# An attention and expert kernel: PSUM banks handed out singly, maxima of several heads in one record, rotation by a swap of neighbours

## The chip, the cores and the metric

The kernel runs on one core of a Trainium2 chip. The metric is the device time of one execution in microseconds (us). TensorE (PE in the rows; PEld is its weight load), VectorE (DVE), ScalarE (ACT), GpSimd (POOL) and SyncE (SP) each take their instructions in order, and wait for each other by semaphores. A lower time is better.

## The reference, cut to what matters

```python
xn = layernorm(x)                                   # x: 8 x 512 x 128
q = (xn @ wq).reshape(8, 512, 16, 8); lat = xn @ w_down
k = (lat @ wk_up)...; v = (lat @ wv_up)...          # 16 heads of 8
q, k = rope(q), rope(k)      # x1*c - x2*s, x1*s + x2*c on neighbours
scores = q k^T / sqrt(8), masked to pages[k] <= pages[q]   # pages of 32
s = softmax(scores) v, heads joined, @ wo
logits = silu(xn @ rw1 + rb1) @ rw2 + rb2           # 8 experts, top 2
y = xn + sum over the two experts of w_e * (silu(xn @ ew1 + eb1) @ ew2 + eb2)
out = x + s * silu(y)
```

## The kernel before

The eight batches of 512 tokens go through attention one after the other, each in four head groups of four heads. The feature axis lies on the partitions: `x_col` is a batch's normalised input, transposed.

For each batch, `proj` (L563) makes q and k. The rotation needs a column and its neighbour, so TensorE makes two products: one with `wq` (or the folded k weights) and one with a copy of them in which neighbours are swapped and one of each pair is negated (prepared at L866 to L871). VectorE multiplies both at once by `turn`, the cosines and sines (L917), and `split` (L919 on) adds the two halves (L922), rounds the sum (L929) and keeps the rest (L931). SP's DMAs copy these into `q_stack` and `k_stack`, and `heads` (L933 on VectorE for groups 0 and 1, L790 on ScalarE for groups 2 and 3) masks `k_stack` into one operand `k_head` for each head.

For each batch and group, six `max` steps find every row's largest score: TensorE multiplies a tile of 128 queries with the keys of a head (L610), VectorE takes the maximum (L946). The list `MAXIMA` says which tile of queries and which heads a step has; tile 0 is computed 256 keys wide though only 128 are read. The negated maxima are transposed (L618), copied by ScalarE (L788) and put into `q_stack` by a DMA, so that the scores come out with the maximum already taken off.

Then come three stages of scores and sums. Two `scores` steps (L630, L633, L634) put transposed scores of two heads each into PSUM, ScalarE takes the exponentials of both (L807), and the `pv` step (L650) adds values and row sums of four heads into one PSUM bank `wide`. There are two such banks, which the groups take in turn. After a group's third stage VectorE copies `wide` to `o_cols` (`o_copy`, L957). A batch is closed by `out_rows` (L662, L971, L972: division by the sums), `out_cols` (L669, L812) and `project` (L676, L818, the product with `wo`).

All other results of TensorE go through a ring of six PSUM banks, handed out as three pairs: every job takes a pair, also one that fills a single bank. `take` makes TensorE wait until the pair's last user has been read, `wait_full` makes the reader wait for TensorE.

The experts' part runs beside it. Router and logits of all batches are computed early; places are counted; GpSimd scatters the rows by 64 indirect DMAs (L1129), two for each tile of 128 tokens; 39 tiles of 256 rows go through two layers in ten bursts of four tiles; GpSimd gathers two rows for each token by 64 indirect DMAs (L1142); VectorE adds them (`combine`, L1078), ScalarE takes `gate`, and VectorE forms the result (L1089, L1091). Gathers go in chunks of three, and chunk c waits for pv step 3 * AT["gather"] + c (L1136), which makes them start in batch 5.

What sets the order: `agenda` (L82) lists every step with a place, a cost and the steps that it follows; the places come from the table `AT`. `program` (L218) walks all engines by these costs, at each turn choosing among the next `LOOK` steps of an engine, and with at most `HELD` jobs waiting for one reader. The order that results is fixed: each engine issues its steps in it, whatever the real times.

Of the kernel before, what the change touches and what calls it, by code (L numbers as in the profile page):

```python
# [6 lines left out]
F32 = mybir.dt.float32  # L7
# [28 lines left out]
NBANK = 6  # L36
# [10 lines left out]
DVE_GROUPS = (0, 1)  # L47
# [5 lines left out]
BANKS = {"x_cols": 1, "proj": 2, "values": 1, "router": 1, "logits": 1, "max": 2, "scores": 2, "neg_max": 1, "out_rows": 2,  # L53
         "out_cols": 1, "project": 1, "ranks": 2, "slots_in": 2, "layer1": 2, "layer2": 2}
# [3 lines left out]
LOOK, DRIFT = 16, 0.1  # L58
HELD = {"act": 3, "dve": 2}
# [10 lines left out]
def last_chunk(b):  # L70
    return (2 * TT * b + 2 * TT - 1) // CHUNK

# [9 lines left out]
def agenda():  # L82
# [26 lines left out]
    for b in range(B):  # L109
# [16 lines left out]
        for which in range(2):  # L126
            job(first[1 + which], ("proj", b, which), 1.9, "dve", 1.24, (x_t, 0.1), (("dve", ("prep", 0, 0)), 0.1),
                *([(("pe", ("proj", b, 0)), 0)] if which else []),
                drain_after=[(("dve", ("split", b - 1, which)), 0)] if b else [(("dve", ("prep", 0, 0)), 0)])
        for which in range(2):  # L130
            add(first[3 + which], "dve", ("split", b, which), 1.85, (("dve", ("proj", b, which)), 0.05),
# [3 lines left out]
        for g in range(NG):  # L135
            at, used = w0 + g, [(pv_at(NSTEP * (b - 1) + 3 * g + 2), 0.2)] if b else []
            engine = "dve" if g in DVE_GROUPS else "act"
            add(first[5] + (g if b else 0.01 * g), "sp", ("stack", b, g), 3.8, (("dve", ("split", b, 1)), 0.1), *used)
            add(at + AT["heads"] if b or g > 1 else -1.8 + 0.02 * g, engine, ("heads", b, g), 1.9 if engine == "dve" else 2.6,
                (("sp", ("stack", b, g)), 2.0), *used, *([(("dve", ("consts", 0, 0)), 0.1)] if b == 0 else []))  # L140
            for m, (i, heads) in enumerate(MAXIMA):
                job(at + AT["max"] + AT["max_step"] * m, ("max", b, NM * g + m), len(heads) * max(2, i + 1) * P / 2200 + 0.06,
                    "dve", len(heads) * (i + 1) * P / 960 + 0.17, ((engine, ("heads", b, g)), 0.1))
# [3 lines left out]
            for j in range(3):  # L147
                n = 3 * g + j
                for half in range(2):
                    job(at + j / 3 + 0.08 * half, ("scores", b, 2 * n + half), 0.41 if j == 1 else 0.53, "act",  # L150
# [3 lines left out]
                add(at + j / 3 + AT["pv"], "pe", ("pv", b, n), (0.95, 0.75, 0.9)[j], (("act", ("scores", b, 2 * n + 1)), 0.1),  # L154
# [1039 lines left out]
```

## Time and profile before

| | us |
|---|---|
| median of 3 runs | 540.76 (538.75 to 543.68) |
| profiled execution, its own time | 539.48 |
| span of that execution | 537.7 |
| TensorE busy in it | 479.8 |
| VectorE busy in it | 385.8 |
| ScalarE busy in it | 332.8 |
| GpSimd busy in it | 136.2 |

The span runs from the first to the last instruction that the profile shows; the execution's own time has 1.8 us more around it. Busy times contain overlaps: matmuls are pipelined, and their ends are modelled, so that TensorE's share is not its share of peak. Batch 0's first scores started at 74 us; the first value sums of batches 1 to 7 started at about 124, 170, 236, 314, 387, 436 and 484 us.

### The profile page before, as it was taken

How to read it: one execution, taken by the hardware profiler on the slowest of the kernel's cores; microseconds unless marked ns; L12 is line 12 of the kernel's file. 1: busy time of each engine (PE TensorE's matmuls, PEld its weight loads, DVE VectorE, ACT ScalarE, POOL GpSimd, SP SyncE). 2: the span in 40 equal slices, each digit the busy share in tenths (PEclk: the TensorE clock that was granted, in tenths of full speed). 3: DMA queues.
4: the chain of work that ended last, by engine and by line, in shares of the span. 5: the costliest groups of instructions: out<-in, count | busy, mean ns of one | idle time of the engine just before them, and what ended most of it. 6: DMA issues, size and time to landing. Idle time of an engine off the chain costs nothing.

```text
span 537.7 us, 9046 instructions
## 1 busy us (share of the span) xinstructions
PE 479.8 (89%) x3223; PEld 320.9 (60%) x3223; DVE 385.8 (72%) x704; ACT 332.8 (62%) x504; POOL 136.2 (25%) x143
## 2 busy tenths in 40 slices
PE   2658999799999998899999999999999998899881
PEld 1345655376556655778767778767765565465441
DVE  5788688878987986355563665465769889998971
ACT  2052886366566566768759577857765754566970
POOL 3022000065777740000000000000000456776510
PEclk9967999899999999999999999999999999999897
DMA  7942226121433347565555644662122225735343
GB/s 170 309 115 84 97 55 153 49 64 50 134 82 85 101 113 202 150 186 154 164 152 142 166 110 119 173 190 58 32 59 53 61 66 147 205 86 157 100 119 93
DMA packets 64677, 64.60 MB, mean 120 GB/s; under 512 B 11097, under 2 KB 48089, under 8 KB 64121
## 3 DMA queue, kind: packets, MB, share of 16 engines
q1 hardware_dynamic: 53616, 47.89, 33.1%
q0 software_dynamic: 4096, 8.40, 5.5%
q10 hardware_dynamic: 6920, 7.74, 4.6%
q8 instruction: 26, 0.43, 0.3%
q14 instruction: 19, 0.15, 0.1%
HBM read 32.27 MB, written 21.24 MB: 100 GB/s over the span
## 4 chain that ended last, share of the span: by engine, by line
PE 56%; POOL 13%; DVE 8%; issue 7%; ACT 6%; SPq 5%; DMA 3%; ACTq 0%; POOLq 0%; DVEq 0%
PE wide L650 10%; PE ring L610 10%; PE ring L630 8%; POOL slot_rows L1129 7%; PE ring L695 6%; PE ring L705 6%; POOL pair_in L1142 5%; DVE row_max L946 4%; PE ring L569 4%; ACT probs L807 3%; PE ring L633 2%; PE ring L618 2%; PE ring L662 1%; PE ring L634 1%; PE ring L686 1%
## 5 line engine op out<-in xcount | busy, mean ns | idle before, releaser
L946 DVE TENSOR_REDUCE row_max<-ring 128x4 f32<-128x512 f32 (+2 forms) x192 | 193.9, 1042 | 67.4 <-PE ring L610 66.2
L807 ACT ACTIVATE probs<-ring 128x768 f32<-128x768 f32 (+1 forms) x192 | 163.9, 880 | 114.8 <-PE ring L634 66.7
L610 PE MATMUL ring<-k_head,q_stack 108*128 108x256 f32 (+2 forms) x512 | 124.3, 362 | 16.5 <-issue 8.4
L1142 POOL DMA_INDIRECT pair_in<-y_rows,place x64 | 62.3, 974 | 255.8 <-PE wide L650 238.4
L610 PEld LDWEIGHTS ring<-k_head,q_stack 108*128 108x128 f32 x512 | 76.8, 197 | 60.7 <-issue 22.9
L650 PE MATMUL wide<-probs,v_cols 128*32 128x512 f32 (+3 forms) x1024 | 90.0, 447 | 0.8 <-ACT probs L807 0.8
L630 PE MATMUL ring<-q_stack,k_head 128*128 128x512 f32 (+1 forms) x256 | 79.9, 412 | 5.0 <-ACT probs L807 3.7
L1129 POOL DMA_INDIRECT slot_rows<-xn,place x64 | 62.6, 978 | 79.3 <-PE wide L650 61.0
L630 PEld LDWEIGHTS ring<-q_stack,k_head 128*128 128x128 f32 x256 | 40.6, 191 | 30.0 <-issue 13.0
L798 ACT ACTIVATE k_head<-k_stack,hmask 128x512 fp32r<-128x512 f32 x64 | 40.8, 709 | 2.6 <-DMA k_stack<-roped_lo 2.6
L650 PEld LDWEIGHTS wide<-probs,v_cols 128*32 128x32 f32 x1024 | 23.8, 109 | 30.6 <-issue 18.9
L633 PE MATMUL ring<-q_stack,k_head 128*128 128x256 f32 x128 | 36.0, 304 | 1.9 <-ACT probs L807 1.3
L705 PE MATMUL ring<-area,work 128*128 128x128 f32 x312 | 36.6, 275 | 0.0
L695 PE MATMUL ring<-slots_t,area 128*128 128x256 f32 x156 | 35.9, 383 | 0.6 <-ACT slots_t L823 0.6
L705 PEld LDWEIGHTS ring<-area,work 128*128 128x128 f32 x312 | 35.7, 192 | 1.2 <-ACT work L829 1.2
L829 ACT ACTIVATE work<-ring,area 128x256 f32<-128x256 f32 x78 | 30.5, 475 | 8.0 <-PE ring L695 7.8
L940 DVE TENSOR_SCALAR k_head<-k_stack,hmask 128x512 fp32r<-128x512 f32 x64 | 26.9, 484 | 11.0 <-DMA k_stack<-roped_lo 10.7
L695 PEld LDWEIGHTS ring<-slots_t,area 128*128 128x128 f32 x156 | 29.1, 190 | 9.4 <-ACT slots_t L823 4.5
L569 PE MATMUL ring<-x_col,w_att 128*128 128x512 f32 x64 | 33.5, 651 | 0.8 <-ACT x_col L770 0.7
L633 PEld LDWEIGHTS ring<-q_stack,k_head 128*128 128x128 f32 x128 | 24.1, 188 | 16.0 <-DVE row_max L946 8.3
L634 PE MATMUL ring<-q_stack,k_head 128*128 128x256 f32 x128 | 33.1, 281 | 0.0
L725 ACT ACT_TABLE_LOAD x25 | 32.1, 1283 | 0.5
(123 smaller groups left out, 471.9 us busy)
## 6 DMA issues: line engine op xcount, KB each, us to landing
area<-w_pack SPq DMA_DIRECT2D x39, 321.0 KB, 3.0
area<-slot_rows SPq DMA_DIRECT2D x39, 128.0 KB, 3.3
y_rows<-work SPq DMA_DIRECT2D x39, 128.0 KB, 2.6
slot_rows<-pair_in ACTq DMA_DIRECT2D x4, 1024.0 KB, 5.2
k_stack<-roped_hi SPq DMA_DIRECT2D x64, 64.0 KB
q_stack<-roped_hi SPq DMA_DIRECT2D x64, 64.0 KB
k_stack<-roped_lo SPq DMA_DIRECT2D x32, 64.0 KB
q_stack<-roped_lo SPq DMA_DIRECT2D x32, 64.0 KB
```

What stands on the lines that cost most here:

```text
L569: last = mm(ps[:, term, :], w_att[:, 2 * which + term, :], x_col[:, b % 2, :], start=True, stop=True)
L610: last = mm(ps[:, at // T, at % T:at % T + width], q_stack[0:MAX0, g, i * P:(i + 1) * P], k_head[0:MAX0, GH * g + r, 0:width], start=True, ...
L630: last = mm(ps[:, r, j * P:T], k_head[:, h, j * P:(j + 1) * P], q_stack[:, g, j * P:T], start=True, stop=True)
L633: mm(ps[:, r, 0:2 * P], k_head[:, h, 3 * P:T], q_stack[:, g, 2 * P:T], start=True, stop=True)
L650: last = mm(wide[g % 2][32 * r:32 * r + 32, dst:T], v_cols[:, tile, GH * g + r, :], probs[:, n % 2, r, src:src + T - dst], start=(tile == ...
L695: last = mm(ps[:, c % 2, f * ROWS:(f + 1) * ROWS], w_ring[:, BURST * (burst % 2) + c, f * P:(f + 1) * P], slots_t[:, c * ROWS:(c + 1) * RO ...
L705: last = mm(ps[:, c % 2, a * E:(a + 1) * E], hidden[:, c, f, a * P:(a + 1) * P], w_ring[:, BURST * (burst % 2) + c, HID + f * E:HID + (f + ...
L798: activation(k_head[:, GH * g + r, :], k_stack[:, g, :], ACT.Copy, scale=hmask[:, r:r + 1]).then_inc(heads_ready[g], 1)
L807: activation(probs[:, n % 2, 2 * half:2 * half + 2, lo:T], ps[:, :, lo:T], ACT.Exp, scale=SCALE).then_inc(exp_done, 1)
L946: reduce(row_max[:, g, i, heads[0]:heads[-1] + 1], ps[:, :, 0:(i + 1) * P], AX, ALU.max).then_inc(max_done, 1)
L1129: G.indirect_dma_start(slot_rows, bass.IndirectOffsetOnAxis(ap=place[:, which, t:t + 1], axis=0), xn[:, t, :], None).then_inc(scattered, 16)
L1142: G.indirect_dma_start(pair_in[:, b % 2, which, t * E:(t + 1) * E], None, y_rows, bass.IndirectOffsetOnAxis(ap=place[:, which, at:at + 1], ...
```

## The change

It has these parts. (1) The ring has seven banks, handed out one by one; a job takes one bank or two neighbouring ones (`need`). `proj`, `ranks`, `layer2` and the maxima of tile 0 take one. (2) The seventh bank comes from the value sums: one `wide` is left, so that the first pv step of a group waits for the `o_copy` of the group just before it. (3) `o_copy` goes from VectorE to ScalarE. (4) The maxima of several heads come from one matmul record: tile 0 has one record of 4 heads by 128 keys in place of four of 256, tile 1 two records of 2 heads by 256 in place of four; tiles 2 and 3 stay. (5) The second projection is gone. VectorE reads the projection from PSUM with a STREAM_SHUFFLE that swaps neighbours, multiplies the projection by the cosines, and `split` multiplies the swapped copy, now in SBUF, by sines that carry the sign. (6) `heads` of every group are shared, two by VectorE and two by ScalarE. (7) The places, `LOOK`, `DRIFT` and `HELD` are new, among them the row statistics of all batches ahead of batch 0's constants, and the gathers three pv steps later.

```diff
-NBANK = 6
+NBANK = 7
-DVE_GROUPS = (0, 1)
+HEADS_BY = (("dve", "dve", "act", "act"),) * NG
-AT = dict(proj=(-0.34, -0.02, 0.42, 1.53, 2.06, 0.31), router=(0.29, 0.09), heads=-1.73, max=-1.46, max_step=0.06, neg=-0.78, pv=0.65,
-          stats=-0.2, route=1.97, scatter=3, burst=(11.41, 1), load=-0.07, gather=23)
+AT = dict(proj=(-1.9, -1.53, -0.34, 1.77, 2.13, -1.16), router=(0.19, 0.04), heads=-1.71, max=-1.29, max_step=0.12, neg=-1.02,
+          pv=0.73, stats=-9.37, route=2.12, scatter=3, burst=(13.14, 1.0), load=0.66, gather=24)
-HELD = {"act": 3, "dve": 2}
+HELD = {"act": 6, "dve": 4}
+O_COPY = "act"
+def need(step):
+    return 1 if step[0] == "max" and MAXIMA[step[2] % NM][0] == 0 else BANKS[step[0]]
...
-                    *([(("dve", ("o_copy", *divmod(w0 + g - 2, NG))), 0.1)] if j == 0 and w0 + g >= 2 else []))
+                    *([((O_COPY, ("o_copy", *divmod(w0 + g - 1, NG))), 0.1)] if j == 0 and w0 + g >= 1 else []))
...
+    def spot(step, t):
+        if need(step) == 1:
+            return min(((max(t, p), (banks[i ^ 1] is not None) if i < NBANK - 1 else 0, [i])
+                        for i, p in enumerate(banks) if p is not None), default=None)
+        return min(((max(t, p, q), i % 2, [i, i + 1]) for i, (p, q) in enumerate(zip(banks, banks[1:]))
+                    if p is not None and q is not None), default=None)
...
-        wide = [ctx.enter_context(nc.psum_tensor(f"wide{i}", [P, T], F32)) for i in range(2)]
+        wide = ctx.enter_context(nc.psum_tensor("wide", [P, T], F32))
...
                 ps = take(pe, ("proj", b, which))
-                for term in range(2):
-                    last = mm(ps[:, term, :], w_att[:, 2 * which + term, :], x_col[:, b % 2, :], start=True, stop=True)
-                last.then_inc(slot_full, 1)
+                mm(ps[:, 0, :], w_att[:, which, :], x_col[:, b % 2, :], start=True, stop=True).then_inc(slot_full, 1)
...
-                width = max(2, i + 1) * P
-                for k, r in enumerate(heads):
-                    at = k * 2 * T // len(heads)
-                    last = mm(ps[:, at // T, at % T:at % T + width], q_stack[0:MAX0, g, i * P:(i + 1) * P],
-                              k_head[0:MAX0, GH * g + r, 0:width], start=True, stop=True)
+                width, each = (i + 1) * P, len(heads) // need(("max", b, m))
+                for k in range(need(("max", b, m))):
+                    r = GH * g + heads[k * each]
+                    last = mm(ps[:, k, 0:each * width].rearrange("p (c w) -> p c w", c=each), q_stack[0:MAX0, g, i * P:(i + 1) * P],
+                              k_head[0:MAX0, r:r + each, 0:width], start=True, stop=True)
...
-                if j == 0 and NG * b + g >= 2:
-                    pe.wait_ge(o_done, NG * b + g - 1)
+                if j == 0 and NG * b + g >= 1:
+                    pe.wait_ge(o_done, NG * b + g)
...
+            def o_copy(b, g):
+                act.wait_ge(pv_done, NSTEP * b + 3 * g + 3)
+                if g == 0 and b >= 1:
+                    act.wait_ge(rows_ready, 2 * b)
+                copy(o_cols[:, g, :], wide[:]).then_inc(o_done, 1)
...
-                tt(rope_t[:, which], ps[:], turn[:], ALU.mult).then_inc(rope_ready, 1)
+                V.stream_shuffle(rope_t[:, which, 1, :], ps[:, 0, :], SWAP)
+                tt(rope_t[:, which, 0, :], ps[:, 0, :], turn[:, 0, :], ALU.mult).then_inc(rope_ready, 1)
...
                 dve.wait_ge(rope_ready, 2 * b + which + 1)
+                link(tt(rope_t[:, which, 1, :], rope_t[:, which, 1, :], turn[:, 1, :], ALU.mult))
                 tt(roped[:, which, :], rope_t[:, which, 0, :], rope_t[:, which, 1, :],
                    ALU.add).then_inc(roped_ready, 1)
...
-            def o_copy(b, g):
-                dve.wait_ge(pv_done, NSTEP * b + 3 * g + 3)
-                V.tensor_copy(o_cols[:, g, :], wide[g % 2][:]).then_inc(o_done, 1)
```

On TensorE, where batch 1 ends and batch 2's second projection (k) and its maxima run. L569 is the projection, L610 the maxima, L630 the scores, L650 the value sums, L662 the output rows. Before:

```order
L630 MATMUL ring<-q_stack,k_head 128x384 x2
L662 MATMUL ring<-ident,o_cols 128x128 x8
L630 MATMUL ring<-q_stack,k_head 128x384 x2
L662 MATMUL ring<-ident,o_cols 128x128 x8
L569 MATMUL ring<-x_col,w_att 128x512 x2
L610 MATMUL ring<-k_head,q_stack 128x256 x8
L650 MATMUL wide<-probs,v_cols 32x512 x4
L610 MATMUL ring<-k_head,q_stack 128x384 x2
```

And now, where L591 is the projection, L632 the maxima, L652 the scores and L672 the value sums:

```order
L652 MATMUL ring<-q_stack,k_head 128x512 x2
L591 MATMUL ring<-x_col,w_att 128x512
L652 MATMUL ring<-q_stack,k_head 128x512 x2
L632 MATMUL ring<-k_head,q_stack 128x512 x5
L652 MATMUL ring<-q_stack,k_head 128x384 x2
L672 MATMUL wide<-probs,v_cols 32x512 x4
L652 MATMUL ring<-q_stack,k_head 128x384 x2
```

One matmul of the projection is left of two, it stands earlier and between two score steps, and the eight records of 256 have become three of 512 (the two others of the five are tile 3's).

Still on TensorE, in batch 2, from the last value sums of group 0 (L650 with 256 and 128) to the first of group 1 (L650 with 512). Before:

```order
L630 MATMUL ring<-q_stack,k_head 128x512 x4
L650 MATMUL wide<-probs,v_cols 32x256 x4
L650 MATMUL wide<-probs,v_cols 32x128 x4
L676 MATMUL ring<-w_in,o_t 128x128 x4
L618 MATMUL ring<-ident,neg_max 8x128 x4
L630 MATMUL ring<-q_stack,k_head 128x384 x4
L610 MATMUL ring<-k_head,q_stack 128x256 x4
L650 MATMUL wide<-probs,v_cols 32x512 x4
```

And now (L672 is the value sums, L632 the maxima, L652 the scores):

```order
L652 MATMUL ring<-q_stack,k_head 128x512 x2
L632 MATMUL ring<-k_head,q_stack 128x512 x2
L672 MATMUL wide<-probs,v_cols 32x256 x4
L672 MATMUL wide<-probs,v_cols 32x128 x4
L632 MATMUL ring<-k_head,q_stack 128x512 x2
L652 MATMUL ring<-q_stack,k_head 128x384 x4
L632 MATMUL ring<-k_head,q_stack 128x512
L672 MATMUL wide<-probs,v_cols 32x512 x4
```

On ScalarE at the same place (exponentials L807, masked keys L798, closing copies L812 and L818 of batch 1, negated maxima L788). Before:

```order
L798 ACTIVATE k_head<-k_stack,hmask 128x512 x4
L807 ACTIVATE probs<-ring 128x2x384 x2
L812 COPY o_t<-ring 128x512
L807 ACTIVATE probs<-ring 128x1024 x2
L818 COPY s_sb<-ring 128x512
L788 COPY rows<-ring 8x512
```

And now (exponentials L829, closing copies L840 and L846, the copy of the value sums L836):

```order
L840 COPY o_t<-ring 128x512
L829 ACTIVATE probs<-ring 128x1024
L846 COPY s_sb<-ring 128x512
L829 ACTIVATE probs<-ring 128x1024
L836 COPY o_cols<-wide 128x512
L829 ACTIVATE probs<-ring 128x2x384 x2
```

Between the two value sums of neighbouring groups TensorE has three maxima records and four score records now, and the copy that the second of them waits for stands on ScalarE right behind the two exponentials of 1024.

On VectorE in the prologue, around the statistics of the last four batches (BN_STATS x16; L946 the maxima of batch 0, L951 and L952 the negation). Before:

```order
L946 TENSOR_REDUCE row_max<-ring 128x2 x4
L951 TENSOR_SCALAR neg_max<-row_max 128x4x4
L952 SCALAR_TENSOR_TENSOR neg_max<-row_max,neg_max 128x4x4
L946 TENSOR_REDUCE row_max<-ring 128x4 x2
L946 TENSOR_REDUCE row_max<-ring 128x2 x3
L890 BN_STATS stats<-area 128x6 x16
L894 TENSOR_TENSOR mv<-stats 128x16
```

And now (L926 to L934 finish the statistics, L910 and L911 are batch 0's constants, L973 its first masked keys):

```order
L922 BN_STATS stats<-area 128x6 x16
L926 TENSOR_TENSOR mv<-stats 128x16
L927 TENSOR_TENSOR mv<-stats 128x16
L928 TENSOR_TENSOR mv<-stats 128x16
L929 TENSOR_SCALAR mean<-mv 128x16
L931 TENSOR_SCALAR mean_neg<-mv 128x16
L932 TENSOR_SCALAR mv<-mv 128x16
L933 TENSOR_TENSOR mv<-mv 128x16
L934 SCALAR_TENSOR_TENSOR var_eps<-mv 128x16
L910 CAST q_stack<-rows 32x512 x4
L911 MEMSET v_cols 128x64
L973 TENSOR_SCALAR k_head<-k_stack,hmask 128x512 x4
```

The statistics of the last four batches have moved from behind the first maxima of batch 0 to ahead of its constants and keys.

## Rows read from the trace of the kernel before

**Rows 1.** The page's part 1: busy time, share of the span, instructions.

```profile
PE 479.8 (89%) x3223; PEld 320.9 (60%) x3223; DVE 385.8 (72%) x704; ACT 332.8 (62%) x504; POOL 136.2 (25%) x143
```

**Rows 2.** Busy time by stretch; the columns are in its first line.

```profile
core 0: us, PE busy (x) PEld busy (x) DVE busy (x) ACT busy (x) POOL busy (x), PEclk, DMA share, GB/s
...
124.00:170.20 46.20, 45.48 (x325) 28.18 (x327) 39.46 (x58) 29.00 (x41) 34.39 (x35) 1.00 0.33 91
...
236.00:314.20 78.20, 77.33 (x545) 58.21 (x544) 45.22 (x75) 56.98 (x92) 0.00 (x0) 1.00 0.54 147
...
436.20:484.30 48.10, 42.72 (x306) 26.01 (x305) 45.58 (x89) 26.65 (x37) 34.79 (x36) 1.00 0.47 130
```

**Rows 3.** Timeline of TensorE, batches 0 to 2: start, us, instruction.

```profile
120.80 0.60 PE L662 MATMUL ring<-ident,o_cols 128*128 128x128 f32 x4
121.23 1.89 PE L569 MATMUL ring<-x_col,w_att 128*128 128x512 f32 x4
122.56 1.52 PE L610 MATMUL ring<-k_head,q_stack 108*128 108x256 f32 x8
...
138.82 0.28 PE L634 MATMUL ring<-q_stack,k_head 128*128 128x256 f32 x1
138.94 1.47 PE L610 MATMUL ring<-k_head,q_stack 108*128 108x512 f32 x4
```

**Rows 4.** Groups by shape: busy, mean ns | idle before, by releaser.

```profile
L569 PE MATMUL ring<-x_col,w_att 128*128 128x512 f32 x64 | 33.5, 651 | 0.8 <-ACT x_col L770 0.7
L610 PEld LDWEIGHTS ring<-k_head,q_stack 108*128 108x128 f32 x512 | 76.8, 197 | 60.7 <-issue 22.9 <-DVE row_max L946 16.7 <-ACT probs L807 12.9
L957 DVE COPY o_cols<-wide 128x512 f32<-128x512 f32 x32 | 22.0, 687 | 4.5 <-PE wide L650 4.3
L917 DVE TENSOR_TENSOR rope_t<-ring,turn 128x1024 f32<-128x1024 f32 x16 | 19.5, 1220 | 11.2 <-PE ring L569 11.2
L922 DVE TENSOR_TENSOR rope_t<-rope_t 128x512 f32<-128x512 f32 x16 | 10.9, 684 | 0.1
L929 DVE CAST roped_hi<-rope_t 128x512 fp32r<-128x512 f32 x16 | 6.8, 427 | 1.2
L812 ACT COPY o_t<-ring 128x512 f32<-128x512 f32 x8 | 4.7, 587 | 5.7 <-PE ring L669 5.6
L807 ACT ACTIVATE probs<-ring 128x768 f32<-128x768 f32 x128 | 102.3, 809 | 75.1 <-PE ring L634 66.7 <-PE ring L630 6.6 <-PE ring L662 0.8
```

**Rows 5.** Timeline of the prologue: VectorE, ScalarE, TensorE.

```profile
46.17 3.18 DVE L890 BATCH_NORM_STATS2 stats<-area 128x6 f32<-128x128 f32 x16
...
53.73 1.65 ACT L764 ACTIVATE xn<-area,shift,rstd 128x128 f32<-128x128 f32 x4 [1.07 <-POOL shift L1119]
...
57.30 0.56 ACT L770 COPY work<-ring 128x512 f32<-128x512 f32 x1
...
59.31 0.66 ACT L776 ACTIVATE slots_t<-ring,rb_col 128x512 f32<-128x512 f32 x1
...
73.99 2.27 PE L630 MATMUL ring<-q_stack,k_head 128*128 128x512 f32 x7
```

**Rows 6.** Timeline of TensorE, batch 6's first value sums.

```profile
436.18 1.06 PE L650 MATMUL wide<-probs,v_cols 128*32 128x512 f32 x8
```

**Rows 7.** The gathers, grouped by shape.

```profile
L1142 POOL DMA_INDIRECT pair_in<-y_rows,place x64 | 62.3, 974 | 255.8 <-PE wide L650 238.4 <-issue 17.4
```

**Rows 8.** The chain that ended last: one gather's landing (start, us, what).

```profile
488.15 4.40 DMA pair_in<-y_rows,place
```

**Rows 9.** Timeline of VectorE, the last combine and the last output rows.

```profile
516.29 2.31 DVE L1078 SCALAR_TENSOR_TENSOR xn<-pair_in,pair_w,xn 128x128 f32<-128x128 f32 x8 [0.23 <-DMA pair_in<-y_rows,place]
...
522.98 0.35 DVE L971 RECIPROCAL inv_sum<-ring 128x32 f32<-128x32 f32 x1
```

**Rows 10.** Who waited for the copies of the value sums (L957): us, times.

```profile
  PEld wide L650: 0.3, 1
```

More of the change, by code:

```diff
@@ L126, in agenda @@
         for which in range(2):
-            job(first[1 + which], ("proj", b, which), 1.9, "dve", 1.24, (x_t, 0.1), (("dve", ("prep", 0, 0)), 0.1),
+            job(first[1 + which], ("proj", b, which), 1.1, "dve", 1.3, (x_t, 0.1), (("dve", ("prep", 0, 0)), 0.1),
                 *([(("pe", ("proj", b, 0)), 0)] if which else []),
@@ L130, in agenda @@
         for which in range(2):
-            add(first[3 + which], "dve", ("split", b, which), 1.85, (("dve", ("proj", b, which)), 0.05),
+            add(first[3 + which], "dve", ("split", b, which), 2.45, (("dve", ("proj", b, which)), 0.05),
                 *([(("dve", ("split", b, 0)), 0)] if which else []),
@@ L149, in agenda @@
                 for half in range(2):
-                    job(at + j / 3 + 0.08 * half, ("scores", b, 2 * n + half), 0.41 if j == 1 else 0.53, "act",
+                    job(at + j / 3 + 0.08 * half, ("scores", b, 2 * n + half), 0.47 if j == 1 else 0.6, "act",
                         0.82 if j else 1.03, (("sp", ("neg", b, g)), 2.0),
@@ L209, in agenda @@
         free = [(("dve", ("split", B - 1, 1)), 0.1)] if b < NG else [
-            (("dve" if g in DVE_GROUPS else "act", ("heads", B - 1, g)), 0.1) for g in range(NG)]
+            ((by, ("heads", B - 1, GH * g + r)), 0.1) for g in range(NG) for r, by in enumerate(HEADS_BY[g])]
         add(end - 1 + 0.02 * b if b < B - 1 else end + 1.3, "sp", ("fetch", b, 0), 1.3, (("sp", ("s_out", b, 0)), 2.0),
@@ L241, in candidate @@
             if e == "pe" and step in drain:
-                open_at = [p for p in pairs if p is not None]
-                if not open_at or sum(r == drain[step] for r in held.values()) >= HELD[drain[step]]:
+                kept = sum(need(other) for other, by in held.items() if by == drain[step])
+                if not spot(step, t) or kept + need(step) > HELD[drain[step]]:
                     continue
-                t = max(t, min(open_at))
+                t = spot(step, t)[0]
             if best is None or t + DRIFT * i < best[0]:
@@ L259, in program @@
         if e == "pe" and step in drain:
-            k = min((p, i) for i, p in enumerate(pairs) if p is not None)[1]
-            pairs[k], held[step] = None, drain[step]
-            place[step], freed[step], holder[k] = slice(2 * k, 2 * k + BANKS[step[0]]), holder[k], step
+            place[step] = spot(step, t)[2]
+            freed[step] = sorted({holder[i] for i in place[step] if holder[i]})
+            held[step] = drain[step]
+            for i in place[step]:
+                banks[i], holder[i] = None, step
         elif step in held and e == held[step]:
-            pairs[place[step].start // 2] = free[e] + 0.15
+            for i in place[step]:
+                banks[i] = free[e] + 0.15
             del held[step]
@@ L734, in prep @@
                 act.wait_ge(prep_pe, 1)
-                copy(wd_t, wide[0][0:L, 0:E]).then_inc(prep_act, 1)
+                copy(wd_t, wide[0:L, 0:E]).then_inc(prep_act, 1)
                 act.wait_ge(prep_dve, 1)
@@ L788, in neg_max_t, with heads @@
                 copy(neg_rows[:, g, :], ps[0:MAX_SLOT, 0, :]).then_inc(neg_rows_ready, 1)
[L790 to L799 removed]
+            def heads(b, h):
+                g, r = divmod(h, GH)
+                if r == HEADS_BY[g].index("act"):
+                    act.wait_ge(k_in[g], 48 * b + 48)
+                    if b == 0:
+                        act.wait_ge(prep_dve, 3)
+                    else:
+                        act.wait_ge(pv_done, NSTEP * (b - 1) + 3 * g + 3)
+                activation(k_head[:, h, :], k_stack[:, g, :], ACT.Copy, scale=hmask[:, r:r + 1]).then_inc(heads_act[g], 1)
             def scores(b, e):
```

122 lines of the change are left out of this document (62 added, 60 removed).

## The prediction

> **What bounds the kernel now.** I read the busy shares first [rows 1]: TensorE 89%, VectorE 72%, ScalarE 62%. No share is an answer by itself, so next come the stretches [rows 2]. In batch 1, which has no expert tiles beside it (124 to 170.2), TensorE is busy 45.5 of 46.2 us and VectorE 39.5. In a batch with expert bursts (236 to 314.2) it is 77.3 of 78.2 against 45.2. So TensorE sets the pace up to batch 6, with VectorE six us behind it where no bursts run. "Busy" flatters TensorE there, since a matmul that follows a wait still has overlapped neighbours, so I price its steps by ends in the timeline and not by busy sums. From batch 6 on VectorE has 45.6 of 48.1 us and GpSimd 34.8 [rows 2]: there gathers and combines decide.
>
> So the sum has two pieces: what the change does to the moment when batch 6's first value sums are done, 436.18 + 1.06 = 437.2 us [rows 6], and what must follow it.
>
> **Second projection, TensorE.** The four records of L569 (q or k, two matmuls of two records each) end at 121.23 + 1.89 = 123.12, and the matmul before them at 120.80 + 0.60 = 121.40 [rows 3]: 1.72 us for two products, 0.86 for one. Each batch loses two products, 1.72 us. Batches 0 and 1 are projected in the prologue; those of batches 2 to 7 are twelve products ahead of 437.2: **10.3 us**. Nothing hides them while TensorE sets the pace.
>
> **Maxima, TensorE.** Per group, eight records of 256 columns become three of 512. By the durations of the rows [rows 3] it is 1.52 against 3/4 of 1.47, a gain of 0.42. By ends it is 124.08 - 123.12 = 0.96 for the eight, and (140.41 - 139.10) x 3/4 = 0.98 for the three: no gain, as the columns saved (2048 to 1536) are partly given back in a dearer record. I take the middle, 0.2; 24 groups of batches 0 to 5 give **5.0 us** (bounds 0 and 10).
>
> **Ring.** The weight loads of the maxima waited 16.7 us for VectorE's maxima and 12.9 for ScalarE's exponentials [rows 4], 29.6 in all, and these are waits for a pair of banks to be read. Seven single banks help a job of one bank; scores and the other maxima still take two neighbours, so that still three of them fit. I take a quarter, **7 us** (bounds 0 and 29.6).
>
> **Prologue.** The last sixteen statistics run on VectorE at 46.17, behind batch 0's maxima; ScalarE's norms wait for their result and start at 53.73, and from there to the first scores at 73.99 it works through four batches of norm, column copy and router activation, 1.65 + 0.56 + 0.66 each, 11.5 us [rows 5]. The new order has the statistics ahead of batch 0's constants. This can move at most 11.5 us of work forward, and costs the first keys 3.2 us plus seven short operations. I take half, **6 us** (bounds 0 and 11.5).
>
> **VectorE.** Each batch loses four copies of 0.687 [rows 4], 2.75 us. The product of 1024 (1.22) becomes a shuffle, a product of 512 out of PSUM and, in `split`, one of 512 out of SBUF. The products have near rows: 0.687 for 512 out of PSUM, 0.684 for a two-operand one in SBUF [rows 4]. A shuffle is not in this trace. I bound it by the cheapest 512 on VectorE, the cast at 0.43, and the dearest near it, 1.22, and take 0.69, as it reads 512 of PSUM once. Then q and k cost 2 x (0.69 + 0.69 + 0.68 - 1.22) = 1.7 more, and a batch 1.05 less in all (between 1.6 less and none). It lies beside TensorE's work and counts as nothing in the sum; it is what rival B goes by. A page of the Trainium skill has a price for it: "VectorE: DVE Perf Modes", section "The perf-mode tier table (the rule you actually need)", allows the shuffle no fast mode and gives about 2400 ns for 2048 elements, so an estimate of 0.6 us for 512; by it VectorE would gain another 0.2 us a batch, and the sum would stay.
>
> **ScalarE.** It takes over the 32 copies: 0.587 for 512 out of PSUM [rows 4], 18.8 us; 332.8 + 18.8 is 69% of the new span. As work it hides beside TensorE. As a wait it may not, see rivals E and D. Queued behind a late copy are the next exponentials, and for these TensorE's next value sums wait. Sharing `heads` moves work between the two engines one for one.
>
> **Sum to batch 6.** 437.2 - 10.3 - 5.0 - 7 - 6 = 408.9.
>
> **From there to the end.** The first gather now waits for this very step, three pv steps later than before. 64 gathers cost 62.3 busy and 17.4 issue [rows 7], 79.7 us; the last lands 4.4 us after [rows 8]; the last combine takes 2.3, and what followed the last output rows of VectorE at 522.98 took 14.7 to the end at 537.7 [rows 9]. With 1 us to start: 1 + 79.7 + 4.4 + 2.3 + 14.7 = 102. Before, the same way took 537.7 - 437.2 = 100.5 with gathers that had begun earlier, so attention alone is not longer than that. I take 102, so the later gathers cost 1.5 us and what the projection and maxima save after 437.2 is not seen. Span 408.9 + 102 = 510.9; with the 1.8 us that the profiled execution has around its span, **512.7 us**, against its own 539.5. The median of the runs, 540.8, is 1.3 above it, well inside their spread.
>
> **Rivals.**
> B, VectorE sets the pace. For it: 39.5 of 46.2 us in batch 1, and it is as much needed after as before [rows 2]. Against: in burst batches it has 33 us free. Then batches without bursts (0, 1, 5) gain 1.05 each in place of 2.5, the burst ones (2 to 4, some 2.5 of them) keep 1.72 + 0.8: 3.2 + 6.3 + 6 of the prologue = 15.5. 437.2 - 15.5 + 102 + 1.8 = **525.5**.
> C, the ring and the prologue give more: half of the 29.6 (15) and all of the 11.5, 13.5 us more than the forecast: **499**. For it: 29.6 us of such waits in one line [rows 4]. Against: two-bank jobs stay at three.
> E, no change: the single `wide`, mild. At each of 31 changes of group the first value sums now wait for the copy of the group just before, where two banks let them wait for one long done: 0.3 us in the whole run [rows 10]. On ScalarE the copy stands right behind the two exponentials of 1024 that the same value sums wait for, so that it is late by itself: 0.59 [rows 4] and 0.2 for the two signals, 0.8 us. 31 x 0.8 = 24.8, so 512.7 + 24.8 = **537.5**. Against it: three maxima records and four score records stand between the two value sums in TensorE's order, some 2 us by the ends of [rows 3], and can cover all of it. A page of the Trainium skill speaks for E: "Perfetto Trace Analysis", section on matmuls under "Optimizing Tensor Performance", wants independent groups of matmuls to go through different banks, so that one bank is emptied while the next fills; the trace of before, with two banks in turn, agrees in that it shows hardly any such wait.
> D, slower: the same wait in full. If two exponentials of 768 also stand ahead of the copy while TensorE has nothing else ready, a change costs 2 x 0.81 + 0.59 [rows 4] and 0.2, 2.4 us: 31 x 2.4 = 74, so **587**. The forecast's gain of 26.8 is used up at 0.86 us a change, and slower by over 1% begins at 1.04. Against it: the next value sums need exponentials that stand ahead of the copy anyway.
>
> **How the numbers follow.** Chances: forecast 0.48 (its own range 502 to 523, from the bounds of the maxima and half of those of ring and prologue), B 0.22, C 0.15, E 0.08, D 0.07. A measurement of this kernel can tell about 1% from no change. Faster by over 1% than 540.8 is below 535.4: forecast, B and C, 0.85. Within 1%: E, 0.08. Slower: D, 0.07. The range goes from a little below C, 494, to a little above B, 530, and leaves out E, D and the rest of C.
>
> **What would show it.** The projection's two records a matmul, 32 in all, and 352 records of maxima. Batch 1's stretch from first to next first value sums near 42.5 to 44 us (46.2 before); if it is 45 and VectorE has no idle time, B. First scores of batch 0 near 68 us. Batch 6's first value sums done near 409, gathers without a gap from there, and the end about 102 us later. VectorE's shuffle near 0.69. The value sums' wait for ScalarE's copy below 10 us in all; some 25 is E, over 35 D. The forecast is wrong if batch 6 is reached later than 425 us, or if the last stretch is over 106 us or under 95.

## The result and the profile after

| | before | changed |
|---|---|---|
| median of 10 runs, us | 540.6 (537.8 to 543.7) | 509.9 (508.0 to 514.5) |
| ratio to before | | 0.945 (0.942 to 0.949) |
| profiled execution, its own time | 539.48 | 511.17 |
| span | 537.7 | 509.3 |
| first scores of batch 0 start | 74.0 | 62.9 |
| first value sums of batch 6 end | 437.2 | 408.2 |
| last value sums end | 520.5 | 492.6 |

The changed kernel is 5.5% faster. Of the 28.4 us that the span lost, 11.1 are gone before the first scores and another 17.9 up to batch 6's first value sums; from there to the end it takes 101.1 us, against 100.5 before.

Busy times and the stretches of batches 1, 3 and 6 in the changed kernel, in the views of [rows 1, 2]:

```profile
PE 450.0 (88%) x3031; PEld 304.2 (60%) x3031; DVE 374.6 (74%) x721; ACT 348.4 (68%) x537; POOL 137.3 (27%) x143
```

```profile
113.20:155.00 41.80, 41.33 (x301) 26.18 (x300) 37.45 (x60) 30.23 (x44) 31.08 (x31) 1.00 0.30 94
...
204.20:277.10 72.90, 72.68 (x521) 54.99 (x522) 47.90 (x81) 59.25 (x97) 0.00 (x0) 1.00 0.49 138
...
407.10:452.00 44.90, 40.31 (x281) 24.11 (x282) 40.18 (x74) 29.14 (x41) 32.64 (x34) 0.96 0.48 139
```

The columns of the last three lines are those of [rows 2]. Batch 1 takes 41.8 us in place of 46.2, a little under the 42.5 to 44 that the prediction named, and TensorE still fills it. The groups of the changed kernel that answer to [rows 4] (L591 projection, L632 maxima, L652 and L655 scores, L836 the copy of the value sums, L947 and L948 the rotation):

```profile
L591 PE MATMUL ring<-x_col,w_att 128*128 128x512 f32 x32 | 21.0, 757 | 1.6 <-ACT x_col L792 1.6
L632 PEld LDWEIGHTS ring<-k_head,q_stack 108*128 108x128 f32 x352 | 58.7, 192 | 36.8 <-ACT probs L829 15.8 <-issue 11.3 <-DVE row_max L978 5.1
L652 PEld LDWEIGHTS ring<-q_stack,k_head 128*128 128x128 f32 x256 | 45.3, 203 | 36.1 <-DMA q_stack<-rows 11.1 <-issue 9.0 <-ACT probs L829 8.3
L655 PEld LDWEIGHTS ring<-q_stack,k_head 128*128 128x128 f32 x128 | 24.1, 188 | 19.4 <-ACT probs L829 7.8 <-DVE row_max L978 4.3 <-DVE o_rows L1001 3.8
L836 ACT COPY o_cols<-wide 128x512 f32<-128x512 f32 x32 | 18.7, 584 | 15.8 <-PE wide L672 15.5
L947 DVE STREAM_SHUFFLE rope_t<-ring 128x512 f32<-128x512 f32 x16 | 11.8, 734 | 0.0
L948 DVE TENSOR_TENSOR rope_t<-ring,turn 128x512 f32<-128x512 f32 x16 | 10.8, 675 | 0.0
```

The projection has 32 records of 64, the maxima 352 of 512, and a shuffle takes 0.734 us. The maxima's weight loads were idle 36.8 us in place of 60.7; the part of it that stands under VectorE's maxima and ScalarE's exponentials fell from 29.6 to 20.9 (5.1 + 15.8). Who waited for the copy of the value sums, now on ScalarE, to be read beside [rows 10]:

```profile
  PEld wide L672: 0.5, 2
```

So the waits that the profile puts down to the single value-sum bank come to 0.5 us in the whole run.

### The profile page after: what moved, and what is told of

Read it like the earlier page. It is cut to its first block, busy times and chain, and to the rows that moved or that the text cites. A ratio compares the mean times of both kernels' runs of the same rounds, so it can differ in the third digit from the quotient of the medians.

```text
span 509.3 us, 8817 instructions
## 1 busy us (share of the span) xinstructions
PE 450.0 (88%) x3031; PEld 304.2 (60%) x3031; DVE 374.6 (74%) x721; ACT 348.4 (68%) x537; POOL 137.3 (27%) x143
## 4 chain that ended last, share of the span: by engine, by line
PE 61%; POOL 8%; DMA 7%; ACT 7%; DVE 6%; SPq 5%; issue 5%; ACTq 0%; DVEq 0%; POOLq 0%
PE wide L672 11%; PE ring L632 10%; PE ring L652 8%; POOL slot_rows L1158 7%; PE ring L717 6%; PE ring L727 6%; PE ring L591 3%; DMA q_stack<-rows 3%; ACT probs L829 3%; PE ring L655 3%; PE ring L684 2%; PE ring L656 2%; PE ring L640 2%; DMA k_stack<-roped_lo 2%; PE ring L708 1%
## 5 line engine op out<-in xcount | busy, mean ns | idle before, releaser
L829 ACT ACTIVATE probs<-ring 128x768 f32<-128x768 f32 (+1 forms) x192 | 162.3, 880 | 74.9 <-PE ring L652 56.0
L632 PE MATMUL ring<-k_head,q_stack 108*128 108x512 f32 (+1 forms) x352 | 111.9, 413 | 4.1 <-DVE row_max L978 2.2
L672 PE MATMUL wide<-probs,v_cols 128*32 128x512 f32 (+3 forms) x1024 | 90.3, 449 | 7.8 <-ACT probs L829 7.8
L652 PE MATMUL ring<-q_stack,k_head 128*128 128x512 f32 (+1 forms) x256 | 83.3, 427 | 12.1 <-DMA q_stack<-rows 9.2
L1158 POOL DMA_INDIRECT slot_rows<-xn,place x64 | 63.9, 998 | 88.2 <-PE wide L672 69.6
L632 PEld LDWEIGHTS ring<-k_head,q_stack 108*128 108x128 f32 x352 | 58.7, 192 | 36.8 <-ACT probs L829 15.8
L652 PEld LDWEIGHTS ring<-q_stack,k_head 128*128 128x128 f32 x256 | 45.3, 203 | 36.1 <-DMA q_stack<-rows 11.1
L672 PEld LDWEIGHTS wide<-probs,v_cols 128*32 128x32 f32 x1024 | 24.1, 110 | 41.2 <-issue 23.7
L973 DVE TENSOR_SCALAR k_head<-k_stack,hmask 128x512 fp32r<-128x512 f32 x64 | 29.7, 492 | 24.5 <-DMA k_stack<-roped_lo 24.5
L821 ACT ACTIVATE k_head<-k_stack,hmask 128x512 fp32r<-128x512 f32 x64 | 44.2, 715 | 2.3 <-DMA k_stack<-roped_lo 2.3
L655 PE MATMUL ring<-q_stack,k_head 128*128 128x256 f32 x128 | 36.3, 312 | 0.9 <-ACT probs L829 0.6
L717 PE MATMUL ring<-slots_t,area 128*128 128x256 f32 x156 | 36.8, 384 | 0.2
L655 PEld LDWEIGHTS ring<-q_stack,k_head 128*128 128x128 f32 x128 | 24.1, 188 | 19.4 <-ACT probs L829 7.8
L836 ACT COPY o_cols<-wide 128x512 f32<-128x512 f32 x32 | 18.7, 584 | 15.8 <-PE wide L672 15.5
```

The costliest lines, as they stand in the source:

```text
L632: last = mm(ps[:, k, 0:each * width].rearrange("p (c w) -> p c w", c=each), q_stack[0:MAX0, g, i * P:(i + 1) * P], k_head[0:MAX0, r:r + ea ...
L652: last = mm(ps[:, r, j * P:T], k_head[:, h, j * P:(j + 1) * P], q_stack[:, g, j * P:T], start=True, stop=True)
L655: mm(ps[:, r, 0:2 * P], k_head[:, h, 3 * P:T], q_stack[:, g, 2 * P:T], start=True, stop=True)
L672: last = mm(wide[32 * r:32 * r + 32, dst:T], v_cols[:, tile, GH * g + r, :], probs[:, n % 2, r, src:src + T - dst], start=(tile == 0), sto ...
L717: last = mm(ps[:, c % 2, f * ROWS:(f + 1) * ROWS], w_ring[:, BURST * (burst % 2) + c, f * P:(f + 1) * P], slots_t[:, c * ROWS:(c + 1) * RO ...
L821: activation(k_head[:, h, :], k_stack[:, g, :], ACT.Copy, scale=hmask[:, r:r + 1]).then_inc(heads_act[g], 1)
```

## The experiments

All ratios are to the kernel before, on the same chip. Its median there was 542.5 to 542.7, so the changed kernel, by its ratio of 0.9451, stands for 512.8. "Over the changed kernel" is the difference of the ratios times 542.6; each ratio is good to some 0.35%, so such a difference to some 2.7 us. Moments such as the first scores are read from one profiled execution of each run. In the cuts of code `...` stands for lines left out.

**1. Projection twice.** Only TensorE's work grows.

```diff
-                mm(ps[:, 0, :], w_att[:, which, :], x_col[:, b % 2, :], start=True, stop=True).then_inc(slot_full, 1)
+                for _ in range(2):
+                    last = mm(ps[:, 0, :], w_att[:, which, :], x_col[:, b % 2, :], start=True, stop=True)
+                last.then_inc(slot_full, 1)
```

> The changed kernel with each of its 16 projection matmuls issued twice into the same bank; the orders of all engines stay. My theory: TensorE sets the pace up to batch 6, so the second product costs 0.86 us each time; 12 of the 16 lie between the first scores and batch 6's first value sums, which moves from 408 to about 418.5, and the time from 510 to about 520 (518 to 522). Rival (the projection was hidden, the gain is the new order's): under 3 us, so below 513.

Measured 0.966 (0.962 to 0.969), 11.1 us over the changed kernel. Batch 6's first value sums end at 420.6, 12.4 later, of which 3.2 are there at the first scores already: between the two, 9.2 for the twelve products, 0.77 each. So TensorE's added work shows nearly in full in the time.

**2. Maxima by head.** As many columns, more records.

```diff
-                    r = GH * g + heads[k * each]
-                    last = mm(ps[:, k, 0:each * width].rearrange("p (c w) -> p c w", c=each), q_stack[0:MAX0, g, i * P:(i + 1) * P],
-                              k_head[0:MAX0, r:r + each, 0:width], start=True, stop=True)
+                    for c in range(each):
+                        r = GH * g + heads[k * each] + c
+                        last = mm(ps[:, k, c * width:(c + 1) * width], q_stack[0:MAX0, g, i * P:(i + 1) * P],
+                                  k_head[0:MAX0, r, 0:width], start=True, stop=True)
```

> The changed kernel with the maxima of tiles 0 and 1 computed by one record for each head again, four of 128 columns and four of 256, into the same banks; orders stay. My theory: 32 groups pay only the records, not columns: eight starts in place of three. By the ends of the rows before (0.12 a record of 256, 0.33 a record of 512) it costs next to nothing, -0.1 to 0.3 us a group, so 509 to 518, and I expect 512. Rival (the cost is counted by records, 0.18 us each): five more records a group, 0.9 us, 24 groups before batch 6: 22 us, so about 530.

Measured 0.945 (0.942 to 0.949): 0.2 us over the changed kernel, no difference. Merging the records gave nothing that can be told from noise. The 128 unread columns of tile 0 were not put back by this run.

**3. Statistics late, by the table.** `stats=-9.37` back to `-0.2`.

> The changed kernel with one number of its table put back, so that the last statistics stand behind batch 0's first maxima again. My theory, as the trace after showed it: the prologue's gain of 11 us (first scores at 62.9 in place of 74.0) comes from them alone; first scores near 73 and the time near 520. Rival (the prologue gained by the lighter projection and the split of the masked keys, too): first scores between 63 and 69, time 511 to 516.

Measured 0.950 (0.946 to 0.954), first scores at 63.8. It told nothing on the question: with the other new places the planner put the last statistics at 29.2 us, still ahead of all maxima. Run 5 mends that.

**4. Copy of the value sums twice.**

```diff
...
+                copy(spare[:], wide[:]).then_inc(spared, 1)
                 copy(o_cols[:, g, :], wide[:]).then_inc(o_done, 1)
```

> The changed kernel with the copy of the value sums made twice on ScalarE, the first into a spare tile; orders stay. It lengthens what the first value sums of the next group wait for by 0.59 us at each of 31 changes of group. My theory (the wait for the single bank is covered by the maxima and scores between): under 6 us, so 510 to 516, and TensorE's wait for this copy stays below 5 us. Rival E (the copy is late by itself at each change): 31 x 0.59 = 18 us, about 528.

Measured 0.949 (0.946 to 0.953), 2.3 over the changed kernel, for 18 us of work put right into the wait. The trace shows TensorE's weight loads of the value sums waiting for this copy for 2.5 us, in place of 0.5. The rest is covered. Rival E falls, and D with it.

**5. Statistics behind the maxima.**

```diff
-        add(AT["stats"] + 0.01 * k, "dve", ("stats", lo, 0), 0.2 * cols + 1.3, (("dve", ("split", 0, 1)), 0))
+        add(AT["stats"] + 0.01 * k, "dve", ("stats", lo, 0), 0.2 * cols + 1.3, (("dve", ("split", 0, 1)), 0),
+            *([(("dve", ("max", 0, 10)), 0)] if k else []))
```

> The changed kernel with the last sixteen statistics held behind five of group 1's maxima of batch 0, where they stood before the change (the run with only the table's number put back had left them ahead of all maxima, and so had said nothing). Theory 1: their place makes the prologue's 11 us; first scores near 73 in place of 63, and the time 10 us over the changed kernel (ratio to before about 0.963). Theory 2: the place is worth little, since ScalarE's norms of the first batches and TensorE's routers fill that time; first scores below 67, time under 4 us over the changed kernel (ratio below 0.953).

Measured 0.961 (0.957 to 0.965), 8.7 over the changed kernel; first scores at 71.7 in place of 62.9, and the 8.8 us are still there at the end.

**6. Statistics first, in the kernel before.** `stats=-0.2` to `-9.37`.

> The kernel before with one number of its table changed, so that all statistics stand ahead of batch 0's constants, and nothing else of the change. Theory 1 (the place makes the prologue's gain): first scores near 64 in place of 74, the time 8 to 11 us under before (ratio 0.980 to 0.985). Theory 2 (the rest of the change makes it, the lighter projection of batches 0 and 1 at half clock and the masked keys shared by two engines): first scores above 70, ratio over 0.992.

Measured 1.002 (0.999 to 1.005); first scores at 74.5. The same move that is worth 8.7 us in the changed kernel is worth nothing in the one before. The timelines suggest why. The prologue ends with the routers of batches 1 to 7, one about 3 to 5 us behind the other; ScalarE loads its table for the exponentials only when it is through with all of them. Their first and last product in the changed kernel:

```profile
38.10 1.06 PE L605 MATMUL ring<-work,w_in 128*128 128x512 f32 x2
...
59.00 1.10 PE L605 MATMUL ring<-work,w_in 128*128 128x512 f32 x2
```

In run 6, where on ScalarE the norms of batches 1 to 4 are done by 35.2:

```profile
50.34 1.13 PE L584 MATMUL ring<-work,w_in 128*128 128x512 f32 x2 [0.67 <-ACT work L770]
...
71.65 1.10 PE L584 MATMUL ring<-work,w_in 128*128 128x512 f32 x2
```

And in run 5 the third and the fourth, with the norms of batches 4 to 7 starting at 53.09 between, and busy times of one stretch behind them (columns as in [rows 2]):

```profile
44.35 1.13 PE L606 MATMUL ring<-work,w_in 128*128 128x512 f32 x2 [0.21 <-ACT work L793]
...
51.54 1.02 PE L641 MATMUL ring<-ident,neg_max 128*8 128x128 f32 x4 [4.23 <-DVE neg_max L986]
...
56.80 2.07 PE L606 MATMUL ring<-work,w_in 128*128 128x512 f32 x2 [0.89 <-ACT work L793]
```

```profile
60.00:65.00 5.00, 5.00 (x17) 3.74 (x16) 3.29 (x6) 3.12 (x7) 0.00 (x0) 0.50 0.00 0
```

The chain of routers must start early and must not run dry. In run 6 it starts at 50, since TensorE has batch 0's maxima of two groups ahead of it in its order; in run 5 it starts early and then waits for the statistics. The changed kernel has both. Part of run 5's loss is TensorE's clock: the engine stands idle from 47.3 to 51.5, and from 50 to 64 us its granted clock is 0.50, the lower of its two levels (1.2 GHz), where the changed kernel has 1.00 between 50 and 60. From the fourth router to the sixth run 5 takes 9.1 us (56.80 to 65.90), the changed kernel 5.8 (50.38 to 56.20), so by an estimate 3.3 of the 8.8 us are the clock's.

**7. Shuffle twice.** The first into a spare tile.

```diff
...
+                V.stream_shuffle(spare[:], ps[:, 0, :], SWAP).then_inc(spared, 1)
                 V.stream_shuffle(rope_t[:, which, 1, :], ps[:, 0, :], SWAP)
```

> The changed kernel with each of its 16 shuffles made twice on VectorE, the first into a spare tile; orders stay. It adds 16 x 0.73 = 11.7 us to VectorE, about as much as the doubled projection added to TensorE (13.8), which cost 11. My theory (TensorE sets the pace, VectorE stands beside it): 0 to 4 us over the changed kernel, ratio 0.945 to 0.953. Rival B (VectorE sets the pace, too): 8 to 12 us, ratio 0.960 to 0.968.

Measured 0.949 (0.946 to 0.952): 2.2 us over the changed kernel for 11.7 us of VectorE. Rival B falls.

**8. Two value-sum banks, six in the ring.** All uses of `wide` become `wide[g % 2]`, and the first value sums wait for the copy of two groups before.

```diff
-NBANK = 7
+NBANK = 6
...
-                if j == 0 and NG * b + g >= 1:
-                    pe.wait_ge(o_done, NG * b + g)
+                if j == 0 and NG * b + g >= 2:
+                    pe.wait_ge(o_done, NG * b + g - 1)
...
```

> The changed kernel with six ring banks, handed out singly, and two banks for the value sums, which the groups take in turn as before the change; the orders are planned anew for it. My theory, by the 7 us that the sum gave the ring and the doubled copy's small cost: the seventh bank is worth a part of these 7 us and the second value-sum bank next to nothing, so 2 to 8 us over the changed kernel (ratio 0.949 to 0.960). Rival E (the single bank costs at each change): under the changed kernel by 5 us or more (ratio below 0.936).

Measured 0.989 (0.985 to 0.992): 23.6 us over the changed kernel, three times my upper end. Since the planner made other orders for it, the next run keeps them.

**9. Six banks, the same order.** The function that places jobs in banks is run again for six banks, with every engine's order given; one PSUM bank lies idle. For seven banks this function gives the changed kernel's own places, so only the number of banks differs.

```diff
...
+PLACE, FREED, DONE = replay(ORDER, 6)
...
-        ring = ctx.enter_context(nc.psum_tensor("ring", [P, NBANK, T], F32))
+        ring = ctx.enter_context(nc.psum_tensor("ring", [P, 6, T], F32))
```

> The changed kernel with six ring banks in place of seven and one value-sum bank (one PSUM bank lies idle); every engine's order is that of the changed kernel, only the banks that jobs take, and so the waits for them, are worked out anew. The run with six banks and two value-sum banks was 23.6 us over the changed kernel, but its orders were planned anew. Theory 1 (the seventh bank itself is worth that): 12 to 24 us over the changed kernel, ratio to before 0.967 to 0.990. Theory 2 (the plan, whose places were chosen for seven banks, made most of it, and the bank is worth the 7 us of my sum or less): 2 to 8 us, ratio 0.949 to 0.960.

Measured 0.996 (0.993 to 0.998): 27.6 us over the changed kernel. Taking the seventh bank out of this order costs almost as much as the whole change gained. The idle time shows where, here the weight loads of the maxima and of the two kinds of scores (L682, L702 and L705 are the L632, L652 and L655 of the changed kernel):

```profile
L682 PEld LDWEIGHTS ring<-k_head,q_stack 108*128 108x128 f32 x352 | 56.5, 189 | 55.3 <-issue 24.2 <-ACT probs L879 21.3 <-DVE row_max L1028 6.8
L702 PEld LDWEIGHTS ring<-q_stack,k_head 128*128 128x128 f32 x256 | 41.9, 193 | 41.2 <-issue 12.5 <-DVE row_max L1028 10.6 <-ACT probs L879 7.6
L705 PEld LDWEIGHTS ring<-q_stack,k_head 128*128 128x128 f32 x128 | 24.1, 188 | 22.6 <-ACT probs L879 10.3 <-issue 5.0 <-DVE o_rows L1051 3.8
```

The idle time before these three groups is 36.8 + 36.1 + 19.4 = 92.3 in the changed kernel and 55.3 + 41.2 + 22.6 = 119.1 here, 26.8 more, beside 27.6 us of time. The two need not agree so well: all weight loads together sat idle 35 us longer, and idle time of weight loads may lie beside running matmuls. Much of the growth is not put down to a reader: 12.9 of the maxima's 18.5 stand under "issue".

**10. The new places in the kernel before.** The table and `DRIFT` of the changed kernel, nothing else (`LOOK` is 16 in both, and `HELD` stays as before).

> The kernel before with the whole table of places, the look-ahead and the drift of the changed kernel, and nothing else of the change. My theory (the gain is TensorE's work and the ring, and the places only fit them): between 0.985 and 1.01 of before. Rival (the new order makes most of the gain by itself): ratio below 0.975.

Measured 1.048 (1.042 to 1.052): slower by 25.8 us, outside what either theory said. The places are no gain by themselves: the first scores start at 70.0, 4.0 earlier than before, and the rest of the run loses that and more. They were chosen for seven banks and the lighter jobs; which of these the old kernel lacks most for them, this run does not show.

**11. Gathers three steps earlier.** Only the semaphore's number; orders stay.

```diff
-                pool.wait_ge(pv_done, min(3 * AT["gather"] + c, NSTEP * B - 1) + 1)
+                pool.wait_ge(pv_done, min(3 * (AT["gather"] - 1) + c, NSTEP * B - 1) + 1)
```

> The changed kernel with each chunk of gathers waiting for the value sums three steps earlier, as before the change; every order stays. My prediction's last step says that the gathers set the end once they start at batch 6's first value sums: then they start near 396 in place of 409, end before 485, and the end moves 2 to 4 us forward, where attention takes over (ratio 0.937 to 0.942). Rival, by the chain of the changed kernel (attention and the copies behind it set the end in any case): less than 1.5 us either way, ratio 0.942 to 0.948.

Measured 0.944 (0.940 to 0.948): 0.5 under the changed kernel, no difference, though the gathers begin at 394.88 in place of 409.01:

```profile
394.88 0.99 POOL L1171 DMA_INDIRECT pair_in<-y_rows,place  x1 [209.85 <-PE wide L672]
...
484.60 0.94 POOL L1171 DMA_INDIRECT pair_in<-y_rows,place  x1 [0.30 <-issue]
```

So the gathers did not set the end.

**12. The last batch's result from SBUF.** For the last batch there is no `s_out`; `fetch` brings only its input, now together with those of the other batches, and the product reads `s_sb`.

```diff
-                dve.wait_ge(fetched[b], 16)
+                if b < B - 1:
+                    dve.wait_ge(fetched[b], 16)
+                else:
+                    dve.wait_ge(s_ready, B)
...
-                link(tt(s_all[:, both, :], s_all[:, both, :], xn[:, both, :], ALU.mult))
+                link(tt(s_all[:, both, :], s_all[:, both, :] if b < B - 1 else s_sb[:], xn[:, both, :], ALU.mult))
```

> The changed kernel with one thing more: the last batch's attention result is multiplied from SBUF, where it was just made, and does not go out to memory and back; its input tile is fetched with those of the other batches. In the changed kernel's chain the way out and back takes from 499.7 to 505.1. If the end hangs on attention and these copies: 4 to 6 us under the changed kernel, ratio 0.934 to 0.938. If the gathers and the last combine set the end: under 1.5 us, ratio above 0.942.

Measured 0.936 (0.933 to 0.940), a median of 507.4: 4.8 us under the changed kernel, the fastest version here. The end of the chain in the changed kernel, with the way out and back:

```profile
493.69 1.98 PE ring L684 x16
...
497.90 1.17 PE ring L698 x8
...
499.71 2.02 DMA s_rows<-s_sb
...
502.12 3.02 DMA k_stack<-in_L_attn_x
```

And in run 12, where the product follows ScalarE's copy at once:

```profile
497.44 1.17 PE ring L701 x8
...
498.63 0.59 ACT s_sb L849
...
499.31 0.70 DVE area L1124
```

## Why the prediction came out near, step by step

The time (512.7 forecast, 509.9 measured) and the moment of batch 6 (408.9 and 408.2) were close. Up to batch 6 the sum forecast 28.3 us and 29.0 were measured, but not in the parts that it was added up from: the prologue gave 5.1 more than its term, and projection, maxima and ring together gave 4.4 less than theirs (17.9 for 22.3). That the two all but cancel is luck. The last stretch had the right length for a wrong reason.

- **Second projection, 10.3: confirmed.** Putting the work back costs 9.2 on the stretch that the sum was made for and 11.1 in all (run 1).
- **Maxima, 5.0: not confirmed, and one of its two prices was misread.** "No gain" by ends took 0.98 us for three records of 512 out of the four in [rows 3]. Between the second and the third of these four the weight load waits for a bank that VectorE is still reading:

```profile
138.82 0.31 PEld L610 LDWEIGHTS ring<-k_head,q_stack 108*128 108x128 f32 x2
139.68 0.30 PEld L610 LDWEIGHTS ring<-k_head,q_stack 108*128 108x128 f32 x2 [0.55 <-DVE row_max L946]
```

  So that price held a wait. In the changed kernel five such records end 1.14 us after the matmul ahead of them (265.78 to 266.92), 0.23 each:

```profile
264.74 1.04 PE L708 MATMUL ring<-ident,area 128*128 128x128 f32 x8
265.53 1.39 PE L632 MATMUL ring<-k_head,q_stack 108*128 108x512 f32 x5
```

  Three are 0.69 against 0.96 for the eight, and 24 groups would have made 6.5 us (an estimate). But by ends run 2's eight records take 0.88 a group (0.40 for the four of 128 columns, 0.48 for the four of 256), 0.19 more than the three, some 6 us in 32 groups, and 0.2 was measured, good to 2.7. So time that TensorE saves in the maxima did not all reach the end, and what they gave stays open. No run put the unread columns of tile 0 back.
- **Prologue, 6: too little, and only half the mechanism.** It gave 11.1, close to the upper bound of 11.5. Run 5 shows 8.8 of it hanging on the place of the statistics, the clock's part included, run 1 shows 3.2 on the lighter projection; the parts overlap. But the statistics were not what the prologue ended on. By the timelines a chain of seven routers was, and run 6 shows that early statistics alone leave the first scores where they were. (The statistics also put eight short operations ahead of the first keys, not seven.)
- **Ring, 7: badly sized as the worth of the bank.** What the sum needed is what is left: 17.9 from the first scores to batch 6, less 9.2 for the projection, 8.7 for maxima, ring and order together, where maxima and ring had been forecast at 12. The waits that the term was taken from fell by 8.7 too (29.6 to 20.9). But the seventh bank in this order is worth 27.6 (run 9) and 23.6 when the order is planned anew (run 8). These need not contradict: the new places lean on the bank, and cost 25.8 in the kernel before, which has only pairs and the heavier jobs (run 10). The gain is that of bank, lighter jobs and order together, and that "a quarter of the waits" came near the remainder is luck. Against the argument that two-bank jobs still number three at most the runs stand: one bank more was enough.
- **VectorE.** Its work fell by 11.2 us, 1.4 a batch where 1.05 was forecast, and the shuffle took 0.734 where I took 0.69. By the Trainium skill, "VectorE: DVE Perf Modes", section "The perf-mode tier table (the rule you actually need)", the estimate had been 0.6; the row is 22% above it, and the row decides. Rival B is out by run 7: 11.7 us on VectorE cost 2.2, while 13.8 on TensorE cost 11.1, although VectorE is busy 37.5 of batch 1's 41.8.
- **The single value-sum bank (E and D).** 0.5 us of waits in the trace, 2.3 us for 18 us of added copies (run 4). The cover that was named, the maxima and scores between, held. The Trainium skill's "Perfetto Trace Analysis", section on matmuls under "Optimizing Tensor Performance", spoke for E with its rule that independent groups of matmuls rotate through different banks. Here the trace shows next to none of the wait that E feared. The ring's jobs are independent groups, too: run 8 sets one bank against the other, and for the ring it is worth far more than for the sums, which are read while other jobs run.
- **The end, 102: right to a microsecond, wrong in why.** The gathers do run without a gap from 409 and end at 490.6, but starting them 14 us earlier changes nothing (run 11), and taking 5 us out of attention's last copies gives 4.8 (run 12). Attention and what follows it set the end. So the prediction was wrong in this step, though not in its length. Why attention did not get shorter from batch 6 on is only argued. There is no projection left to save there: the last one starts at 387.7, and in the kernel before at 435.2. And the changed kernel's chain has waits that the chain before lacks: two groups of the last batch wait for the DMA of their maxima (464.78 and 481.97). Ahead of the second ScalarE has a table load, six gates and another table load:

```profile
464.78 3.90 DMA q_stack<-rows
...
475.35 1.28 ACT L747
...
479.99 1.28 ACT L747
...
481.97 2.88 DMA q_stack<-rows
...
484.90 3.40 PE ring L652 x8
```

  The kernel before has the same table loads and gates, but there exponentials and scores follow at once:

```profile
498.44 1.28 ACT L725
...
503.07 1.28 ACT L725
...
505.41 1.34 PE ring L630 x4
```

  No run took these waits away, so what they cost is not known.

What stays open: how much of the 23 to 28 us six banks could win back with places chosen for them; why so much of TensorE's added wait in run 9 stands under "issue"; what the maxima gave; and what `HELD`, the shared `heads` and the copy's move to ScalarE are worth, which no run took back alone.

## What to carry to other kernels

Where an order is fixed by a plan, undo one part in the same order and also let it be planned anew: the worth of a bank, of a place and of a lighter job is not the sum of their single effects, and a move that gives 9 us in one kernel gave none in its parent. Here a bank that many short jobs share was worth more than a second one behind a copy that other work covers; doubling the copy told that it was covered. And an end that comes out at the forecast time is no proof of its cause: move the supposed bound and see whether the end moves.

A planned order also brings its own forecast, which the prediction did not use. `program` in the printed kernel walks the plan in modelled time. That walk ends at 548.0 us for the kernel before, 514.1 for the changed one, 538.9 for run 8 and 570.0 for run 10 (figures of the plan, not of the chip); by the measured ratios these kernels take 542.6, 512.8, 536.4 and 568.4. It had the worth of the bank and the loss by the places alone, which the guesses missed.

## What was not expected of the hardware

A matmul record of fewer than 256 columns saved little. The maxima's records of 512 columns end 0.23 us apart and those of 256 0.12 apart, but in run 2 four of 128 columns end 0.40 after the matmul ahead of them, 0.10 each:

```profile
122.12 0.88 PE L653 MATMUL ring<-q_stack,k_head 128*128 128x384 f32 x4
122.84 0.56 PE L633 MATMUL ring<-k_head,q_stack 108*128 108x128 f32 x4
```

A swap between neighbouring partitions cost little more than a plain copy: 0.734 us for 128 x 512 out of PSUM, against 0.687 for the copy [rows 4].
